# Logits of batches 2 and 3 as split products, and a new order of work in an attention tile

### What is the reference?

```python
B, S, S2, D = 4, 256, 64, 256      # x is (4, 256, 256), ctx_2048 is (4, 64, 256)
def _layer_norm(x, scale, offset):
    mu = jnp.mean(x, axis=-1, keepdims=True)
    var = jnp.var(x, axis=-1, keepdims=True)
    return (x - mu) * jax.lax.rsqrt(var + LN_EPS) * scale + offset
def _cross_attention(q_in, kv_in, ...):           # H = 16 heads, K = 128
    qh, kh, vh = (q_in @ wq + bq), (kv_in @ wk + bk), (kv_in @ wv + bv)      # reshaped to (b, ., H, K)
    kh, vh = kh with one row bias_k appended, vh with one row bias_v
    logits = jnp.einsum('bqhk,bthk->bhqt', qh, kh) / sqrt(K)
    weights = jax.nn.softmax(logits, axis=-1)
    ctx = jnp.einsum('bhqt,bthk->bqhk', weights, vh).reshape(b, q_len, H * K)
    return ctx @ wo + bo
x = _L0_xattn_ref(x, ctx_2048, mask, ...)
x = x + _cross_attention(_layer_norm(x, ...), ctx_2048, ...)   # attention(0) below
x = x + _cross_attention(_layer_norm(x, ...), ctx_2048, ...)   # attention(1) below
x = x + gelu(_layer_norm(x, ...) @ w_fc1 + b_fc1) @ w_fc2 + b_fc2
```

### Which lines change?

The logits of batches 2 and 3 (tiles 4 to 7 of each attention) are made by `mm3` from fp32r parts. ScalarE copies hT and pieces of AC to their high parts, GpSimd subtracts to get the low parts; an AC piece is one batch and eight heads, and its four pieces are spread over four tiles. VectorE normalises the tile after next ahead of the sums, and takes the moments one tile earlier still; two of the four moments ahead of the MLP move a tile earlier, and the small copy between the two steps of the moments is left out. TensorE transposes the normalised tile ahead of the next logits instead of behind the transposes of the weights. hTm of the MLP alternates between two PSUM banks. Loops over batches 1 and 2 are unrolled. `BATCH_END`, semaphores and `batch_moments(k, parts)` are adjusted to match, and in layer 1 GpSimd calls `tile1(t, 1)` for its first six tiles.

```diff
@@ -185,6 +185,14 @@
         w0h, w0l = (over(n, [P, 2, 2, D], "fc1", i * F) for i, n in enumerate(("w0h", "w0l")))
         ctx0h, ctx0l = (over(n, [P, DC, CK], "pxm", i * H * KEYS) for i, n in enumerate(("ctx0h", "ctx0l")))
 
+        HT_SPLIT = TILES - HALF
+        hTh = [over(f"hTh{i}", [P, DC, P], "pT0", HP * P + i * DC * P) for i in range(2)]
+        hTl = [over(f"hTl{i}", [P, DC, P], "pT0", HP * P + (2 + i) * DC * P) for i in range(2)]
+        ACh = [[over(f"ACh{layer}{b}", [P, DC, H, S2], where) for b, where in zip((2, 3), places)]
+               for layer, places in enumerate((("xT", "mask"), ("xT", "ring0")))]
+        ACl = over("ACl", [P, DC, B, H, S2], "AC")
+        AC_PIECES = {1: (2, 0), 2: (2, 1), 3: (3, 0), 4: (3, 1)}
+
         hTm = [z[:].rearrange("p (c t) -> p c t", c=DC) for z in (z0, z1)]
         hTmh, hTml = over("hTmh", [P, DC, B * S], "xT"), over("hTml", [P, DC, B * S], "mask")
 
...
@@ -242,7 +250,7 @@
         o_ps = bank6[:, 0:D]
         hT_ps = bank7[:, 0:D]
 
-        hTm_ps = [[bank7, bank7, bank7, s_banks[:, 2, :]][i // 2][:, i % 2 * D:(i % 2 + 1) * D] for i in range(TILES)]
+        hTm_ps = [[bank7, s_banks[:, 2, :]][i // 2 % 2][:, i % 2 * D:(i % 2 + 1) * D] for i in range(TILES)]
         g_ps = [s_banks[:, 0, :], s_banks[:, 1, :]]
...
                 head_columns(HP + k, 2 * k, B)
             pool.wait_ge(m_done, HALF)
             pool.wait_ge(out_bias_done, 1)
-            for n in range(2, 4):
-                x_plus_bias(n - 2, 0)
-            rstd_of(ln_of1(4), eps1[:])
-            x_plus_bias(2, 0)
-            with pool.Fori(5, TILES + 2) as n:
-                rstd_of(ln_of1(n), eps1[:])
-                x_plus_bias(n - 2, 0)
+
+            def hT_low(n, layer):
+
+                j = n - layer * TILES - HALF
+                pool.wait_ge(hT_hi, layer * HT_SPLIT + j + 1)
+                pool.tensor_tensor(hTl[n % 2][:], hT[n % 2][:], hTh[n % 2][:].bitcast(F32), ALU.subtract).then_inc(hT_lo, 1)
+
+            def ac_low(t, layer, c):
+
+                b, half = AC_PIECES[t]
+                heads = slice(half * HP, (half + 1) * HP)
+                pool.wait_ge(ac_hi, layer * 2 * HALF + (t - 1) * DC + c + 1)
+                pool.tensor_tensor(ACl[:, c, b, heads], AC[:, c, b, heads], ACh[layer][b - 2][:, c, heads].bitcast(F32),
+                                   ALU.subtract).then_inc(ac_lo, 1)
+
+            def tile1(t, layer):
+
+                n = layer * TILES + t
+                if t >= 2:
+                    pool.wait_ge(ln_done, ln_of1(n + 2) + 1)
+                else:
+                    pool.wait_ge(sub_done, n + 1)
+                if t in AC_PIECES:
+                    ac_low(t, layer, 0)
+                if t == 1:
+                    ac_low(t, layer, 1)
+                elif t == 2:
+                    x_plus_bias(n - 1, layer)
+                if t != 1:
+                    x_plus_bias(n, layer)
+                if 1 <= t < (TILES - 3 if layer else TILES - 1):
+                    rstd_of(ln_of1(n + 3), eps1[:])
+                if 2 <= t < TILES - 2:
+                    pool.wait_ge(pm_done, n + 1)
+                    hT_low(n + 2, layer)
+                if t in AC_PIECES and t >= 2:
+                    ac_low(t, layer, 1)
+
+            for t in range(TILES):
+                tile1(t, 0)
             for n in range(TILES + 2, TILES + 4):
                 rstd_of(ln_of1(n), eps1[:])
             with pool.Fori(SLOTS + 1, LAYERS * SLOTS) as r:
...
@@ -762,6 +799,16 @@
                 act.wait_ge(hT_mm, n + 1)
                 act.wait_ge(s_mm, n - 1)
                 hT_out_of(hT_ps, n, p, layer)
+                if n - layer * TILES >= HALF:
+                    act.wait_ge(hT_out, DC * (n + 1))
+                    nc.scalar.copy(hTh[p][:], hT[p][:]).then_inc(hT_hi, 1)
+
+            def ac_high(b, half, layer):
+
+                heads = slice(half * HP, (half + 1) * HP)
+                act.wait_ge(ac_out, (layer + 1) * H)
+                for c in range(DC):
+                    nc.scalar.copy(ACh[layer][b - 2][:, c, heads], AC[:, c, b, heads]).then_inc(ac_hi, 1)
 
             def exp1(n):
                 act.wait_ge(sub_done, n + 1)
@@ -813,15 +860,20 @@
                             nc.scalar.activation(px[:, HP:], px[:, HP:], ACT.Exp, scale=SCALE1).then_inc(exp_done, 1)
                         else:
                             exp1(n + p)
+                            if not last:
+                                hT_copies(n + p + 2, p, layer)
+                            elif p == 0 and layer + 1 == LAYERS:
+                                hTm_copies(0)
                             tail_weights(n + p)
-                        if last and p == 0 and layer + 1 == LAYERS:
-                            hTm_copies(0)
                         pT_copy(n + p, 0)
                         if first and p == 0 and layer == 0:
                             oT0_copy(TILES - 1, last_oT0_ps)
                         pT_copy(n + p, 1)
                         if not last:
-                            hT_copies(n + p + 2, p, layer)
+                            if first and p == 0:
+                                hT_copies(n + p + 2, p, layer)
+                            if n + p + 1 - n0 in AC_PIECES:
+                                ac_high(*AC_PIECES[n + p + 1 - n0], layer)
                         elif layer + 1 < LAYERS:
                             hT_copies(n + p + 2, p, layer + 1)
                             for q in range(2 - p):
@@ -831,7 +883,7 @@
 
                 n0 = layer * TILES
                 pair(n0, first=True)
-                with act.Fori(1, B - 1) as b:
+                for b in range(1, B - 1):
                     pair(b * 2 + n0)
                 pair(n0 + TILES - 2, last=True)
 
...
-                nc.vector.tensor_copy(carrier[:], stats[:, 0:1])
+                if not isinstance(n, int):
+                    nc.vector.tensor_copy(carrier[:], stats[:, 0:1])
                 nc.vector.bn_aggr(mv[:], stats[:]).then_inc(ln_mv, 1)
 
             def ln_normal(out, x, n):
...
@@ -1228,12 +1281,12 @@
                         i = 2 * b + p
                         n = n0 + i
                         mlp = last and layer + 1 == LAYERS
-                        ahead = p if last else i + 2
+                        moments_ahead = i < (TILES - 3 if layer else TILES - 1)
                         if first and p == 0:
                             first_tile(layer)
                             continue
                         if mlp and p == 0:
-                            batch_moments(1)
+                            batch_moments(1, range(2, HALF))
                         scores_out(n, b, layer, first)
                         if first:
                             if layer == 0:
@@ -1245,7 +1298,12 @@
                         if mlp and p == 0:
                             batch_normal(1)
                         if not mlp and not first:
-                            ln_moments(tile_of(ahead), ln_of1(n + 2))
+                            dve.wait_ge(hT_mm, n + 1)
+                            ln_normal(xn[p][:], tile_of((i + 2) % TILES), ln_of1(n + 2))
+                        if moments_ahead and i:
+                            ln_moments(tile_of((i + 3) % TILES), ln_of1(n + 3))
+                        elif layer and i == TILES - 3:
+                            batch_moments(1, range(2))
                         sums(n)
                         if last and p == 1 and not mlp:
                             dve.wait_ge(rs_done, n + 1)
@@ -1253,15 +1311,11 @@
                             divide(slice(0, HP), half_pm)
                             divide(slice(HP, DH), pm_done)
                             x_add(n - 1, i - 1)
-                        if not mlp and not first:
-                            dve.wait_ge(hT_mm, n + 1)
-                            ln_normal(xn[p][:], tile_of(ahead), ln_of1(n + 2))
                         if mlp or not (last and p == 1):
                             weights(n)
-                        if mlp or not (last and p == 1):
                             x_add(n - 1, i - 1)
                 pair(0, first=True)
-                with dve.Fori(1, B - 1) as b:
+                for b in range(1, B - 1):
                     pair(b)
...
@@ -1691,6 +1745,17 @@
                     pe.wait_ge(ac_out, LAYERS * H)
                 elif some(n):
                     pe.wait_ge(sx_done, n)
+                layer, heads = n // TILES, [slice(half * HP, (half + 1) * HP) for half in range(2)]
+                if b >= 2:
+                    pe.wait_ge(ac_lo, layer * 2 * HALF + (b - 1) * 2 * DC)
+                    pe.wait_ge(hT_lo, n - layer * TILES - HALF + 1 + layer * HT_SPLIT)
+                    for half in range(2):
+                        for c in range(DC):
+                            last = mm3(sx_ps[:, half], (hTh[p][:, c], hTl[p][:, c]),
```

(21 more changed lines are left out.)

### Where does the old version spend its time?

The page is one execution under the profiler, slowest core; times in us unless marked ns, Lnnn a source line. Parts: engine busy times, 40 slices in busy tenths (PEclk is TensorE's granted clock), DMA queues, the critical chain, the costliest instruction groups (busy, mean ns, idle before and its releaser), DMA issues.

```text
span 364.4 us, 6651 instructions
## 1 busy us (share of the span) xinstructions
PE 353.0 (97%) x2196; PEld 277.0 (76%) x2196; DVE 274.4 (75%) x448; ACT 210.5 (58%) x425; POOL 80.9 (22%) x154
## 2 busy tenths in 40 slices
PE   8999999999999999999999999999999999999996
PEld 7778878878886666666788888975567656789896
DVE  1797998998997987988864586557888897584551
ACT  3477778778876533544577777753544538553320
POOL 1040514514524024111110100000111142426000
PEclk9999999999999999999999999999999999999999
DMA  7990530530501506000021657601000000000001
GB/s 228 362 215 39 175 117 2 173 115 0 176 0 66 214 13 212 19 0 0 0 59 36 192 180 227 176 3 58 2 0 0 0 1 2 0 3 29 31 0 58
DMA packets 19896, 28.98 MB, mean 80 GB/s; under 512 B 6528, under 2 KB 15520, under 8 KB 19488
## 3 DMA queue, kind: packets, MB, share of 16 engines
q1 hardware_dynamic: 18784, 28.55, 25.0%
q10 hardware_dynamic: 1088, 0.12, 0.2%
HBM read 27.58 MB, written 1.08 MB: 79 GB/s over the span
## 4 chain that ended last, share of the span: by engine, by line
PE 77%; DVE 11%; ACT 4%; issue 3%; POOL 2%; DMA 1%; DVEq 0%; POOLq 0%; ACTq 0%
PE bank L1356 30%; PE s_banks L1356 18%; PE s_banks L1361 5%; PE s_banks L1362 5%; PE s_banks L1363 5%; PE bank L1424 3%; PE bank L1707 3%; PE bank L1362 2%; PE bank L1363 2%; PE bank L1361 2%; DVE mx L1168 1%; DVE sm L1177 1%; DVE sx L1164 1%; DMA BQ<-key_terms 1%; ACT pxm L768 1%
## 5 line engine op out<-in xcount | busy, mean ns | idle before, releaser
L1356 PE MATMUL bank<-VW,pT 128*128 128x256 f32 (+1 forms) x256 | 59.7, 385 | 2.4 <-ACT pT L781 1.6
L1356 PE MATMUL s_banks<-AC,hT 128*128 (+1 forms) x124 | 56.2, 594 | 0.5 <-ACT hT L668 0.5
L1356 PEld LDWEIGHTS bank<-VW,pT 128*128 128x128 f32 x256 | 47.2, 190 | 12.3 <-issue 2.8
L1356 PEld LDWEIGHTS s_banks<-AC,hT 128*128 128x128 f32 x124 | 23.1, 190 | 23.1 <-issue 21.7
L446 POOL TENSOR_TENSOR ve<-mv,eps 128x1 f32<-128x1 f32 x20 | 5.8, 288 | 151.7 <-DVE mv L921 151.7
L1356 PE MATMUL bank<-ring,vT 128*128 128x256 f32 x128 | 33.0, 382 | 1.5 <-issue 1.4
L775 ACT ACTIVATE pxm<-pxm,rs 128x64 f32<-128x64 f32 x56 | 14.9, 339 | 23.4 <-DVE rs L1179 23.4
L781 ACT COPY pT<-bank 128x512 f32<-128x512 f32 x32 | 17.4, 588 | 18.4 <-PE bank L1707 18.3
L661 ACT COPY VW<-bank 64x512 f32 (+1 forms) x32 | 18.7, 583 | 15.1 <-PE bank L1356 14.9
L768 ACT ACTIVATE pxm<-pxm 128x1040 f32<-128x1040 f32 x14 | 15.0, 1074 | 20.0 <-DVE pxm L1172 20.0
L1356 PEld LDWEIGHTS bank<-ring,vT 128*128 128x128 f32 x128 | 22.2, 190 | 4.6 <-issue 2.7
(11 more groups left out here) (178 smaller groups left out, 887.2 us busy)
## 6 DMA issues: line engine op xcount, KB each, us to landing
ring<-in_heads_dram SPq DMA_DIRECT2D x20, 512.0 KB, 3.6
ring<-in_heads_dram SPq DMA_DIRECT2D x24, 256.0 KB, 3.0
BQ<-key_terms SPq DMA_DIRECT2D x8, 512.0 KB, 4.0
fc<-in_fc_dram SPq DMA_DIRECT2D x2, 1024.0 KB, 6.0
X<-in_x_tok_dram SPq DMA_DIRECT2D x1, 1024.0 KB, 9.7
out_dram<-X SPq DMA_DIRECT2D x8, 128.0 KB, 1.9
xT<-in_xT_dram SPq DMA_DIRECT2D x1, 768.0 KB, 10.9
rows<-in_rows_dram SPq DMA_DIRECT2D x4, 128.0 KB, 8.2
```

The costliest lines, as they stand in the source:

```text
L1356: return nc.tensor.matmul(out, lhsT, rhs, start=(k == 0), stop=(k == n - 1), **kw)
```

### How fast was the old version?

| what | value |
|---|---|
| median of 3 runs | 366.42 us (366.03 to 366.47) |
| the profiled execution: its time, its span | 366.23 us, 364.4 us |
| TensorE busy (share of the span) | 353.0 us (97%) |
| VectorE, ScalarE, GpSimd busy | 274.4 us (75%), 210.5 us (58%), 80.9 us (22%) |
| chain that ended last, by engine | PE 77%, DVE 11%, ACT 4%, issue 3%, POOL 2%, DMA 1% |
| granted TensorE clock | full speed in all 40 slices |

### Did it help?

New time over old: 0.9911, so faster.

The changed kernel took 363.06 us (median of 4 runs, 362.65 to 363.47), against 366.38 us for the kernel before in the same comparison (366.03 to 366.47). The ratio is 0.9911, with a 95% interval of 0.9894 to 0.9928: 3.3 us faster. The profiled execution took 363.14 us and its span is 361.4 us.

A forecast was written before the change was run, and what follows sets the result against it. TensorE was taken as the bound in the middle attention tiles. 366.4 - 5.0 + 2.1 + 1.4 - 1.0 - 0.3 gave 363.6 us, then 363.2 us with part of the late exponential absorbed; range 361.2 to 366.0 us.

The forecast's parts named there:

- 0.4 us was taken off without a sum of its own: Whole kernel: part of the late exponential is absorbed by the shorter VectorE order, taking 363.6 us to 363.2 us.
- TensorE bounds these tiles: Middle of an attention layer: TensorE sets the pace, so time taken from it is won while it stays above VectorE's chain.
- Eight tiles gain 0.62 us each, 5.0 us: Batches 2 and 3, four tiles per layer: twelve split products take 2.8 us instead of 3.43 us, -5.0 us.
- The transposes of hT (the normalised tile), moved ahead of the logits, cost 0.21 us in ten tiles, 2.1 us, and tile 1 of layer 0 gives 0.3 us back: Five tiles per layer: transposes no longer fill a gap, +2.1 us; layer 0's tile 1, where TensorE waits for VectorE, -0.3 us.
- ScalarE's copies of AC delay tile 1's exponential, 0.7 us in each layer: Each layer's start: two copies delay the exponential 1.2 us against 0.5 us slack in VectorE's weights, +1.4 us in all.
- the forecast's way to the slower side: Attention tiles: GpSimd's subtractions lengthen VectorE's operations; VectorE bounds at about 8.5 us a tile, ending at 368 us; slower chance 0.09.
- The MLP border gains 1.0 us, since half of the moments move ahead of it and a wait for a bank goes: Border to the MLP: TensorE's 0.75 us wait for normalised tiles shrinks and a transpose bank wait goes, -1.0 us.

### Why was the prediction right, and which of its terms were not?

The kernel went from 366.4 to 363.1 us, where 363.2 us was forecast. The main cause is the split of the logits of batches 2 and 3 into fp32r parts: TensorE sets the pace in the attention tiles, and with the logits of batches 2 and 3 as one fp32 product again and everything else kept the kernel took 367.3 us, 4.2 us more. The new order alone, without any split, took 366.48 us, which is the time before. The total was met in part by luck. The terms added up to 363.6 us, and 0.4 us was taken off without a sum of its own; the split brought 0.7 us less than its term, and the other terms together came out about 1.2 us better than theirs.

- **TensorE bounds these tiles.** Right. A step, the distance from TensorE's transposes of one tile's softmax weights to those of the next, went from about 8.3 to 7.9 us in the split tiles, and the transposes still follow the end of the logits directly.
- **Eight tiles gain 0.62 us each, 5.0 us.** The size per tile was right (0.64 us in seven steps: 8.55 to 7.9 and 8.33 to 7.68 us). The eighth was not: the step at the MLP border is 8.76 us with fp32 logits and 8.91 us with split ones. VectorE ends last there: two layer-norm moments that ended 0.3 us behind the longer logits now end 0.9 us behind the shorter ones, ahead of the addition of the key terms, and the division of the weights took 1.30 us beside GpSimd instead of 0.96 us. With only the last tile back in fp32 that step grew by just 0.35 us. This term measured 4.2 to 4.3 us, where 5.0 us was forecast. A term counted by tiles must be checked in each tile, and the border's tile had its own limit.
- **The transposes of hT (the normalised tile), moved ahead of the logits, cost 0.21 us in ten tiles, 2.1 us, and tile 1 of layer 0 gives 0.3 us back.** About right. With fp32 logits everywhere, the new order has steps of 8.55 us with the transposes and 8.33 us without them. All attention steps together grew by 1.63 us against a net 1.8 us. Taking it back brought nothing: with the hT transposes behind those of the weights again, and ScalarE's copies and GpSimd's low part of hT later to match, the split tiles went only from 7.92 to 7.83 us, because VectorE then ended last, its normalisation lengthened by GpSimd from 0.41 to 0.82 us. The whole kernel took 364.59 us so, and 363.50 us with GpSimd's rstd first at the border, no less than the changed one. The transposes alone were not moved back in any run.
- **ScalarE's copies of AC delay tile 1's exponential, 0.7 us in each layer.** Wrong, and this is the step that failed. In layer 0 the exponential did start 1.07 us later (134.32 instead of 133.25) and VectorE's weights ended at 137.95 instead of 137.44, but TensorE's logits, pushed back 0.22 us by the transposes, ended only at 138.23: it cost nothing. In layer 1 it was not late at all, 3.05 us after tile 0's transposes of the weights in both kernels: in the kernel before, the exponential had waited 1.12 us for VectorE there, and the copies (254.98 to 256.12) filled that wait. The term carried a reading of layer 0 over to layer 1, where the weights also had 0.05 us of slack and not 0.5 us. What cost time was GpSimd. It was still subtracting when VectorE's division in layer 1's tile 1 began, and the division took 1.73 us instead of 0.96 us. With GpSimd held back until that division was done, the division took 0.96 us and the step fell from 7.49 to 6.76 us. The place cost 0.7 to 0.8 us, not 1.4 us, and the forecast's way to the slower side (GpSimd lengthening VectorE's operations) was its true mechanism, in layer 1's tile 1 and less at the MLP border, in place of all tiles.
- **The MLP border gains 1.0 us, since half of the moments move ahead of it and a wait for a bank goes.** Right in kind, and too small. With the new order alone the two border steps fell from 9.70 and 5.90 us to 8.77 and 5.38 us, 1.45 us. Which of its parts (the earlier moments, the second bank, ScalarE's order) brings how much was not run apart.

Summed, the split, the attention tiles' new order, GpSimd's delay and the border: -4.3 + 1.6 + 0.8 - 1.45 = -3.35 us, against 3.3 us measured.

GpSimd's 28.8 us of extra work did not make VectorE the bound. VectorE's adding of the key terms has one operand in PSUM and took 1.22 us beside a subtraction in layer 0's tile 1 (139.13 to 140.35, while GpSimd worked from 138.65 to 141.15), as it did without one. Most of GpSimd's pieces fall beside such operations, beside the moments (0.43 us, as without GpSimd), or beside TENSOR_REDUCE, which stayed at 1.24 us (257.32, beside the subtraction that began at 257.28).

### What carries over to other kernels?

Take the saving of a faster product per tile, and then ask in each tile that differs from the rest (the first, and the one at a border) whether another engine ends within less than that saving: here the splits of the last two tiles of layer 1 gave 0.5 us together and not 1.3 us. A slack or a wait read in one layer is to be read again in the next. Work given to an idle GpSimd was free here where VectorE at that moment read PSUM or reduced; beside an elementwise VectorE operation on SBUF it cost nearly the whole overlap, so place it by what runs beside it, or hold it back with one wait. Transposes that filled a gap cost their full length (0.2 us a tile) once they stood ahead of the logits; the run that moved them back gained only 0.09 us a tile, since another engine then set the pace.

### What did the runs show of the hardware?

In layer 1's tile 1 of the changed kernel, VectorE's division of the weights and GpSimd's work on SBUF did not run at half speed beside each other: nearly the whole of one came behind the other. GpSimd's two subtractions ran from 257.28 to 259.79 and were not longer than elsewhere (about 1.26 us each). The division that VectorE began at 258.88 ended at 260.61, 0.82 us behind them (alone it takes 0.96 us), and GpSimd's next operation, on 128x1 elements, took 0.92 us instead of 0.19 us and ended at 260.66, right behind the division. The Trainium skill's page "SBUF — State Buffer", section "SBUF: two separate sides", says that the pair of ports that VectorE and GpSimd share is an exclusive lock, held for the whole instruction, and that a VectorE instruction with two SBUF inputs takes it against a GpSimd one that reads SBUF. The trace agrees for that division (pxm and rs both lie in SBUF), all but 0.14 us of which came behind the subtractions, and for the addition with one operand in PSUM, which took 1.22 us beside a subtraction as without one. The normalisation with one SBUF tensor and two per-partition scalars also went from 0.41 to 0.82 us beside a GpSimd subtraction, in the kernel with the hT transposes put back.

Three fp32r products of 128x512 took 0.70 us of TensorE (0.234 us from one start to the next) where one fp32 product, two instructions in the trace, took 0.86 us (four in 3.43 us), at full granted clock in both. So the split into high and low parts gained about a fifth of the product's time here.
